# A graph network on one core: layer one's lane keys as one-hots from ScalarE instead of VectorE

## The chip, the cores and the metric

The kernel runs on one core of one Trainium2 chip. The metric is device time in microseconds (us) of one execution; three runs of the kernel before gave 2624.18, 2627.43 and 2629.19 us, so its median is 2627.43 us. The engines are called as in the profile: PE is TensorE (PEld its weight loads), DVE is VectorE, ACT is ScalarE, POOL is GpSimd, SP is SyncE.

## What is computed

Two layers of attention over the same graph of 3125 nodes and 100000 edges, with edges sorted by their destination. The change is in the edge loop of the first layer, which computes this part of the reference:

```python
K = (h @ Wk).reshape(n, H, DH)          # n = 3125, H = 8, DH = 16
V = (h @ Wv).reshape(n, H, DH)
score = jnp.einsum('ehd,ehd->eh', K[src], Q[dst]) / np.sqrt(DH)
score = jnp.exp(jnp.clip(score, -5.0, 5.0))
m = V[src] * score[:, :, None]
wV = jax.ops.segment_sum(m, dst, num_segments=n)
z = jax.ops.segment_sum(score, dst, num_segments=n)
```

## The kernel before

The program runs stages one after the other: it loads and orders the edges, computes node values, runs layer one's edges (`edges0`), the nodes between the layers (`nodes1`) and layer two's edges (`edges1`). Only `edges0` is changed.

Nodes are cut into 25 blocks of 125. Edges are cut into items of up to 128 edges that all go to one block, an edge to a partition; an item's edge knows its destination as a place 0 to 124 in the block, its lane. A step of `edges0` takes four items (G = 4, so GP = 512 edges), and there are 202 steps (808 items). Buffers go round in rings: the gathered rows `kv`, the key rows `rows`, the one-hots `oh` and the messages `msg` have four places, `oht`, `prod`, `score` and `clip` two, and PE's expansion has a single bank of PSUM.

What a step n does, and on which engine:

- POOL, `gather` (L1193): four indirect DMAs bring the K and V rows of the source nodes of 4 x 128 edges. It waits for the indices (`idx_ready`, made by ACT) and for the messages of step n - 4 (`msg_ready`), whose buffer it reuses.
- SP, `load` (L1204): the 512 lanes of step n, in float16, broadcast to all 128 partitions (`rows`). It waits until the lane keys of step n - 4 are made (`onehot_t`). Behind its last load stand four stores of tables for layer two (`it.store`, L877 to L885).
- DVE, `onehots` (L1254): `oht`, the one-hot with lanes on partitions and edges along the row: 1 where the edge's lane equals the partition's number (`net.part1`). bf16, one tensor_scalar over 128x512.
- PE, `expand` (L1303): twelve bf16 matmuls of `oht` with the three bf16 parts of the queries; this copies each edge's query from its block. It waits for `onehot_t` and for the product of step n - 1, which frees the bank.
- DVE, `scores` (L1260, L1263, L1266): product of expanded queries and gathered K, sums over the 16 values of a head, clipping. It waits for the expansion and for the gathered rows.
- ACT, `exps` (L1223): the exponential of the clipped scores.
- DVE, `messages` (L1271): V times the exponentials.
- ACT, `onehots` (L1230, L1235): `oh`, the one-hot with edges on partitions: for each of four items the absolute distance of the lane numbers from the edge's own lane (`apart`, Abs with a bias for each partition), then Relu(1 - distance) over 128x512.
- PE, `add` (L1313, L1315): float32 matmuls of `oh` with messages and exponentials, added up in PSUM for each block.

The order on an engine's queue is written out by hand. DVE's step n: keys of n, scores of n - 1, messages of n - 2, and in the first 72 steps one operation of the plan for layer two (`pieces`, lines 904 to 1022), over up to 128x1024 values. ACT's step n: one-hots of n, wait for the gathered rows of n, copy of the indices for step n + 4 (L1241), exponentials of n - 1. PE's step n: expansion of n, addition of n - 2. Loops after the first turns are hardware loops over four steps.

Of the kernel before, what the change touches and what calls it, by code (L numbers as in the profile page):

```python
# [18 lines left out]
ALU = mybir.AluOpType  # L19
ACT = mybir.ActivationFunctionType  # L20
AX_X = mybir.AxisListType.X
PE = mybir.EngineType.PE
F32, BF16, F16, I32 = mybir.dt.float32, mybir.dt.bfloat16, mybir.dt.float16, mybir.dt.int32

P = 128
# [20 lines left out]
GP = G * P  # L46
# [46 lines left out]
def over_turns(eng, steps, step, peeled=1):  # L93


    turns = steps // RING
    for n in range(RING * peeled):
        step(n, n % RING, n // RING)
    with eng.Fori(peeled, turns) as turn:
        for s in range(RING):  # L100
            step(turn * RING + s, s, turn)
    for n in range(turns * RING, steps):
        step(n, n % RING, turns)
# [38 lines left out]
def there(n):  # L142

    return not isinstance(n, int) or n >= 0
# [8 lines left out]
def cols(start, size):  # L153
    return bass.ds(start, size)


def spread(ap, shape):
    return ap.broadcast_to(shape)
# [6 lines left out]
def build(nc, a, out):  # L165
    with ExitStack() as ctx:
# [45 lines left out]
        with ExitStack() as early:  # L212
            def held(name, shape, dt):
                return early.enter_context(nc.sbuf_tensor(name, shape, dt))

            net.h = held("h", [P, NB, D], F32)
            net.rho_rows = held("rho_rows", [P, L1.cols, P], F32)
            net.src_rows = held("src_rows", [P, L1.cols, P], F32)
            with ExitStack() as first:
                def held0(name, shape, dt):  # L220
                    return first.enter_context(nc.sbuf_tensor(name, shape, dt))

                net.w_qkv0 = held0("w_qkv0", [P, 3 * D], F32)
                with nc.sbuf_tensor("raw", [P, JT, KW, P], I32) as raw:
                    run(start, raw)
                run(sort_edges)
                net.local0 = held0("local0", [P, L0.cols * P], F32)
                net.src0 = held0("src0", [P, L0.cols * P], I32)
                net.blocks0 = held0("blocks0", [1, L0.cols * P], I32)
                net.own1 = held0("own1", [P, L1.cols, KW, P], I32)  # L230
                net.next1 = held0("next1", [P, L1.cols, P], I32)
                net.base1 = held0("base1", [P, L1.cols], F32)
                q0 = held0("q0", [P, NB * 3 * D], BF16)
                run(nodes0, q0)
                run(edges0, q0)
            run(nodes1)
# [17 lines left out]
def sems(nc, stage, *names):  # L254

    return [nc.alloc_semaphore(f"{stage}_{x}") for x in names]
# [895 lines left out]
def edges0(net, q0):  # L1152
# [3 lines left out]
    nc = net.nc  # L1156
    Z = NB * D
    LAST = L0.steps - 1
    with ExitStack() as ctx:
        def sb(name, shape, dt):  # L1160
            return ctx.enter_context(nc.sbuf_tensor(name, shape, dt))
# [6 lines left out]
        rows_loaded = sems(nc, "m0", *[f"rows_loaded{s}" for s in range(RING)])  # L1168
        kv = sb("kv", [P, RING, G, 2 * D], F32)
        idx = sb("idx", [P, RING, G], I32)  # L1170
        rows = sb("rows", [P, RING, GP], F16)
        oht = sb("oht", [P, 2, GP], BF16)
# [4 lines left out]
        msg = sb("msg", [P, RING, G, D + H], F32)  # L1177
        qe = net.psum[:, 7 * BANK:8 * BANK]
        apart = sb("apart0", [P, G, P], F32)
        distances, = sems(nc, "m0", "distances")  # L1180
        it = Derive(net, ctx)
        PEELED = 18
        block = ctx.enter_context(nc.Block())
# [1 line left out]
        @block.gpsimd  # L1185
        def _(pool):
            def gather(n, s, turn):
                pool.wait_ge(idx_ready, n + 1)
                if there(n - RING):
                    pool.wait_ge(msg_ready, n - (RING - 1))  # L1190
                settle(pool, passed_pool)
                for i in range(G):
                    pool.indirect_dma_start(kv[:, s, i, :], None, net.kv0,  # L1193
                                            bass.IndirectOffsetOnAxis(ap=idx[:, s, i:i + 1], axis=0))\
                        .then_inc(gathered[s], 16)

            over_turns(pool, L0.steps, gather)
# [16 lines left out]
        @block.scalar  # L1214
        def _(act):
            for s in range(RING):
                act.copy(idx[:, s, :], net.src0[:, s * G:(s + 1) * G]).then_inc(idx_ready, 1)

            it.floats(act)

            def exps(m, s):
                act.wait_ge(clipped, m + 1)
                act.activation(msg[:, s, :, D:D + H], clip[:, s % 2, :].rearrange("p (g h) -> p g h", h=H),  # L1223
                               ACT.Exp, scale=1.0 / 4).then_inc(exp_ready, 1)

            def onehots(n, s):
                if there(n - 1):
                    act.wait_ge(onehot, n)
                for i in range(G):
                    act.activation(apart[:, i, :], net.lane[:, :], ACT.Abs, bias=net.local0[:, cols(n * G + i, 1)],  # L1230
                                   scale=-1.0).then_inc(distances, 1)
                if there(n - RING):
                    act.wait_ge(added, n - (RING - 1))
                act.wait_ge(distances, n * G + G)
                act.activation(oh[:, s, :, :], apart[:, :, :], ACT.Relu, bias=net.ones[:, 0:1], scale=-1.0)\  # L1235
                    .then_inc(onehot, 1)

            def step(n, s, turn):
                onehots(n, s)
                act.wait_ge(gathered[s], (turn + 1) * (16 * G))  # L1240
                act.copy(idx[:, s, :], net.src0[:, cols(n * G + TURN, G)]).then_inc(idx_ready, 1)  # L1241
                if there(n - 1):
                    exps(n - 1, (s - 1) % RING)

            over_turns(act, L0.steps, step)
            exps(LAST, LAST % RING)

        @block.vector
        def _(dve):
            def onehots(n, s, turn):  # L1250
                dve.wait_ge(rows_loaded[s], (turn + 1) * 16)
                if there(n - 2):
                    dve.wait_ge(queries, n - 1)
                dve.tensor_scalar(oht[:, s % 2, :], rows[:, s, :], net.part1[:, 0:1], None, ALU.is_equal)\  # L1254
                    .then_inc(onehot_t, 1)

            def scores(m, s, turn):
                dve.wait_ge(queries, m + 1)
                dve.wait_ge(gathered[s], turn)
                dve.tensor_tensor(prod[:, s % 2, :].rearrange("p (g d) -> p g d", d=D), kv[:, s, :, 0:D],  # L1260
                                  qe.rearrange("p (g d) -> p g d", d=D), ALU.mult).then_inc(prod_ready, 1)
                dve.wait_ge(prod_ready, m + 1)
                dve.tensor_reduce(score[:, s % 2, :], prod[:, s % 2, :].rearrange("p (g d) -> p g d", d=DH),  # L1263
                                  AX_X, ALU.add).then_inc(score_ready, 1)
                dve.wait_ge(score_ready, m + 1)
                dve.tensor_scalar(clip[:, s % 2, :], score[:, s % 2, :], -5.0 * 4, 5.0 * 4, ALU.max, ALU.min)\  # L1266
                    .then_inc(clipped, 1)

            def messages(m, s):
                dve.wait_ge(exp_ready, m + 1)  # L1270
                dve.tensor_tensor(msg[:, s, :, 0:D].rearrange("p g (h d) -> p g h d", d=DH),  # L1271
                                  kv[:, s, :, D:2 * D].rearrange("p g (h d) -> p g h d", d=DH),
                                  spread(msg[:, s, :, D:D + H].unsqueeze(3), [P, G, H, DH]), ALU.mult)\
                    .then_inc(msg_ready, 1)

            def step(n, s, turn):
                onehots(n, s, turn)
                if there(n - 1):
                    scores(n - 1, (s - 1) % RING, (turn + 1 if s else turn) * (16 * G))
                if there(n - 2):  # L1280
                    messages(n - 2, (s - 2) % RING)
                if isinstance(n, int):
                    next(pieces, None)

            pieces = it.derive(dve)
            over_turns(dve, L0.steps, step, peeled=PEELED)
            assert next(pieces, None) is None
            scores(LAST, LAST % RING, (LAST // RING + 1) * 16 * G)
            for m in (LAST - 1, LAST):
                messages(m, m % RING)  # L1290
# [1099 lines left out]
```

## Time and profile before

| | |
|---|---|
| median of the runs | 2627.43 us |
| the profiled execution | 2633.79 us, span 2631.9 us |
| busy in the span | PE 79%, POOL 66%, DVE 64%, ACT 46% |
| layer one's edge loop | some 118 to 1178 us of the span |
| gathers of layer one | 808, busy 794.1 us on POOL |
| mean granted clock of PE | 0.648 of full speed |

How to read it: a row of the profile gives a group of instructions by line and engine, its operands as output<-inputs, its count, and its duration. In the timeline the first number is the start in us from the start of the span, the second the time that the group took, and brackets hold the idle time of the engine just before it with what ended it ("issue" is idle time for which the profile shows no wait). The arrival of gathered rows can be read from the start of the product on DVE (L1260), where it waited for the DMA.

### The profile page before, as it was taken

The page shows a single profiled execution, that of the slowest core. Times are in us where ns is not written, and L with a number is a line of the kernel's source. Part 1 is how long each engine was busy: PE and PEld are TensorE (multiplying, and loading weights), DVE is VectorE, ACT ScalarE, POOL GpSimd, SP SyncE. Part 2 cuts the span into 40 slices and gives each one's busy share as a digit, 9 for nine tenths or more (in the row PEclk, how much of TensorE's full clock was granted, in tenths as well). Part 3 has the DMA queues.
Part 4 walks back from the last instruction along what each step waited for, and adds up shares of the span by engine and source line. Part 5 has one row for each costly group of instructions (what it writes and reads, how often), then busy time and mean ns, then how long its engine had stood idle before and what let it go on. Part 6 is the DMA issues. An engine that isn't in the chain of part 4 may idle for free. (4 is left out here: it accounts for less than half of the span.)

```text
span 2631.9 us, 54805 instructions
## 1 busy us (share of the span) xinstructions
PE 2066.1 (79%) x11784; PEld 1689.5 (64%) x11785; DVE 1673.5 (64%) x3742; ACT 1202.4 (46%) x3809; POOL 1726.8 (66%) x1795
## 2 busy tenths in 40 slices
PE   2389989999999999976484777777778877778774
PEld 1188888988899999975243555555555555555543
DVE  3476765444444444446685777777777777777764
ACT  2244444444444444425663445444444454444453
POOL 1477777777777777740007777777777777777771
PEclk9655555555555555558696667767777677777776
DMA  3544444444444444462399766666666666666651
GB/s 86 147 126 124 123 122 120 130 129 130 129 130 129 129 129 129 130 117 21 115 332 302 198 160 157 157 159 159 159 155 160 160 157 160 157 160 158 156 122 36
DMA packets 278674, 378.97 MB, mean 144 GB/s; under 512 B 70988, under 2 KB 216169, under 8 KB 278619
## 3 DMA queue, kind: packets, MB, share of 16 engines
q0 software_dynamic: 84816, 235.59, 34.4%
q1 hardware_dynamic: 190218, 140.94, 20.0%
q10 hardware_dynamic: 3588, 1.84, 0.3%
q8 instruction: 21, 0.34, 0.1%
q14 instruction: 31, 0.25, 0.0%
HBM read 320.87 MB, written 57.33 MB: 144 GB/s over the span
## 5 line engine op out<-in xcount | busy, mean ns | idle before, releaser
L1879 POOL DMA_INDIRECT kv_<-kv,idx_ x912 | 878.5, 963 | 478.3 <-issue 264.7
L1193 POOL DMA_INDIRECT kv<-kv,idx x808 | 794.1, 983 | 278.8 <-issue 238.4
L1313 PE MATMUL psum<-msg,oh 128*128 128x128 f32 x1616 | 616.8, 485 | 43.0 <-issue 42.0
L2274 PE MATMUL psum<-q,oht_ 128*128 x2736 | 363.9, 257 | 214.1 <-DVE prod_ L2107 188.2
L2274 PEld LDWEIGHTS psum<-q,oht_ 128*128 128x128 bf16 x2736 | 263.2, 104 | 339.9 <-issue 275.9
L1313 PEld LDWEIGHTS psum<-msg,oh 128*128 128x128 f32 x1616 | 430.0, 325 | 66.6 <-issue 66.4
L1260 DVE TENSOR_TENSOR prod<-kv,psum 128x512 f32<-128x512 f32 x202 | 138.9, 688 | 469.7 <-DMA kv<-kv,idx 461.4
L1315 PEld LDWEIGHTS psum<-msg,oh 128*128 128x128 f32 x1616 | 435.0, 328 | 0.0
L2306 PE MATMUL psum<-msg_,oh_ 128*48 128x144 f32 x1824 | 349.7, 357 | 18.2 <-ACT oh_ L2058 14.5
L1315 PE MATMUL psum<-msg,oh 128*128 128x8 f32 x1616 | 346.8, 288 | 0.0
L1303 PE MATMUL psum<-q,oht 128*128 x2424 | 310.6, 298 | 35.8 <-DVE prod L1260 34.1
L2306 PEld LDWEIGHTS psum<-msg_,oh_ 128*48 128x48 f32 x1824 | 268.5, 156 | 105.8 <-issue 71.2
L1303 PEld LDWEIGHTS psum<-q,oht 128*128 128x128 bf16 x2424 | 267.5, 134 | 64.6 <-issue 39.7
L1241 ACT COPY idx<-src 128x4 int32 (+1 forms) x202 | 39.0, 193 | 572.0 <-DMA kv<-kv,idx 572.0
L1999 ACT COPY idx_<-src 128x4 int32 (+1 forms) x228 | 43.8, 192 | 528.3 <-DMA kv_<-kv,idx_ 527.9
L2107 DVE SCALAR_TENSOR_TENSOR prod_<-kv_,psum 128x512 f32<-128x512 f32 x228 | 156.2, 685 | 190.9 <-DMA kv_<-kv,idx_ 138.6
L1230 ACT ACTIVATE apart<-lane,local 128x128 f32<-128x128 f32 x808 | 257.8, 389 | 10.4 <-issue 10.4
L2053 ACT ACTIVATE apart<-lane,rho 128x48 f32<-128x48 f32 x912 | 229.1, 323 | 0.0
L2112 DVE TENSOR_REDUCE score_<-prod_ 128x32 f32<-128x512 f32 x228 | 156.4, 686 | 7.8
L2018 ACT COPY out_<-psum 48x576 f32<-48x576 f32 x228 | 143.5, 630 | 19.5 <-PE psum L2306 10.6
L2158 DVE TENSOR_TENSOR msg_<-kv_,psum 128x512 f32<-128x512 f32 x228 | 150.1, 679 | 3.5 <-ACT msg_ L2011 3.2
L1235 ACT ACTIVATE oh<-apart,ones 128x512 f32<-128x512 f32 x202 | 145.8, 722 | 8.2 <-PE psum L1315 1.7
(325 smaller groups left out, 2412.3 us busy)
## 6 DMA issues: line engine op xcount, KB each, us to landing
rows_<-key_rows SPq DMA_DIRECT2D x228, 128.0 KB
rows<-local_rows SPq DMA_DIRECT2D x202, 128.0 KB, 3.4
table<-out_ SPq DMA_DIRECT2D x228, 78.8 KB
kv<-qkv SPq DMA_DIRECT2D x25, 660.0 KB
kv_<-kv,idx_ POOLq DMA_INDIRECT x912
kv<-kv,idx POOLq DMA_INDIRECT x808
q_parts<-q_parts SPq DMA_DIRECT2D x25, 480.0 KB
q<-q_parts SPq DMA_DIRECT2D x25, 480.0 KB, 8.9
```

The source lines that it names most:

```text
L1193: pool.indirect_dma_start(kv[:, s, i, :], None, net.kv0, bass.IndirectOffsetOnAxis(ap=idx[:, s, i:i + 1], axis=0))\
L1230: act.activation(apart[:, i, :], net.lane[:, :], ACT.Abs, bias=net.local0[:, cols(n * G + i, 1)], scale=-1.0).then_inc(distances, 1)
L1303: last = pe.matmul(qe[:, i * D:(i + 1) * D], oht[:, s % 2, i * P:(i + 1) * P], q0[:, cols(blocks[i] * (3 * D) + part * D, D)], start=(part ...
L1313: pe.matmul(net.psum[:, cols(blocks[i] * D, D)], oh[:, s, i, :], msg[:, s, i, 0:D], start=False, stop=False, skip_group_check=True)
L1315: last = pe.matmul(net.psum[:, cols(blocks[i] * H + Z, H)], oh[:, s, i, :], msg[:, s, i, D:D + H], start=False, stop=False, skip_group_che ...
L1879: pool.indirect_dma_start(kv[:, s, i, :], None, net.kv1, bass.IndirectOffsetOnAxis(ap=idx[:, s, i:i + 1], axis=0))\
L2053: act.activation(apart[:, i, :], net.lane[:, 0:LANES], ACT.Abs, bias=net.rho[:, cols(m * G + i, 1)], scale=-1.0).then_inc(distances, 1)
L2107: dve.scalar_tensor_tensor(out=prod[:, o, :].rearrange("p (g d) -> p g d", d=D), in0=kv[:, s, :, 0:D], scalar=DH ** -0.5, in1=ps[:, 0:BANK ...
L2112: dve.tensor_reduce(score[:, o, :], prod[:, o, :].rearrange("p (g d) -> p g d", d=DH), AX_X, ALU.add).then_inc(score_ready, 1)
L2158: dve.tensor_tensor(msg[:, j, :, 0:D].rearrange("p g (h d) -> p g h d", d=DH), kv[:, s, :, D:2 * D].rearrange("p g (h d) -> p g h d", d=DH ...
L2274: last = pe.matmul(ps[:, i * D:(i + 1) * D], oht[:, o, i * P:(i + 1) * P], q1[:, cols(groups[i] * (3 * D) + part * D, D)], start=(part == ...
L2306: last = pe.matmul(ps[0:LANES, at:at + ROW], oh[:, j, i, :], msg[:, j, i, :], start=True, stop=True)
```

## The change

ACT makes the lane keys. It takes the absolute difference of each loaded lane from its partition's number into a new float32 tile `off` (Abs, scale -1, bias `part1`), then Relu(1 - off) into `oht`. Both are activations of 128x512. They stand at the start of ACT's step n, ahead of its own one-hots. A new semaphore, `offs`, orders the second behind the first; `off` is used again once the keys of step n - 1 are made, and `oht` once the expansion of n - 2 is done. DVE's tensor_scalar and its waits are gone. SP and PE wait for `onehot_t` as before, which ACT now raises.

```diff
@@ edges0 @@
         apart = sb("apart0", [P, G, P], F32)
-        distances, = sems(nc, "m0", "distances")
+        off = sb("off0", [P, GP], F32)
+        distances, offs = sems(nc, "m0", "distances", "offs")
...
+            def keys(n, s, turn):
+                act.wait_ge(rows_loaded[s], (turn + 1) * 16)
+                if there(n - 1):
+                    act.wait_ge(onehot_t, n)
+                act.activation(off[:, :], rows[:, s, :], ACT.Abs, bias=net.part1[:, 0:1], scale=-1.0)\
+                    .then_inc(offs, 1)
+                if there(n - 2):
+                    act.wait_ge(queries, n - 1)
+                act.wait_ge(offs, n + 1)
+                act.activation(oht[:, s % 2, :], off[:, :], ACT.Relu, bias=net.ones[:, 0:1], scale=-1.0)\
+                    .then_inc(onehot_t, 1)
+
             def step(n, s, turn):
+                keys(n, s, turn)
                 onehots(n, s)
...
         @block.vector
         def _(dve):
-            def onehots(n, s, turn):
-                dve.wait_ge(rows_loaded[s], (turn + 1) * 16)
-                if there(n - 2):
-                    dve.wait_ge(queries, n - 1)
-                dve.tensor_scalar(oht[:, s % 2, :], rows[:, s, :], net.part1[:, 0:1], None, ALU.is_equal)\
-                    .then_inc(onehot_t, 1)
-
...
             def step(n, s, turn):
-                onehots(n, s, turn)
                 if there(n - 1):
```

## Rows read from the trace of the kernel before

**Rows 1.** The page, part 1: busy us, share of the span and instructions by engine.
```profile
PE 2066.1 (79%) x11784; PEld 1689.5 (64%) x11785; DVE 1673.5 (64%) x3742; ACT 1202.4 (46%) x3809; POOL 1726.8 (66%) x1795
```
**Rows 2.** By window: us; PE, PEld, DVE, ACT, POOL busy (count); PE clock, DMA share, GB/s.
```profile
300.00:490.00 190.00, 171.59 (x989) 161.00 (x988) 118.54 (x218) 79.67 (x249) 146.74 (x142) 0.52 0.46 123
700.00:900.00 200.00, 190.83 (x1098) 182.06 (x1098) 96.44 (x200) 90.05 (x280) 151.85 (x159) 0.50 0.49 129
```
**Rows 3.** Timeline of POOL: start us, us, operation [idle before and its end].
```profile
601.99 1.07 POOL L1193 DMA_INDIRECT kv<-kv,idx  x1 [0.30 <-issue]
...
607.13 0.95 POOL L1193 DMA_INDIRECT kv<-kv,idx  x1 [0.30 <-issue]
```
**Rows 4.** The gathers of 490 to 1132 us: duration ns min/median/max, first and last start.
```profile
L1193 POOL DMA_INDIRECT kv<-kv,idx x507: 942/947/1405, 490.2 to 1131.1; - x169
```
**Rows 5.** Groups by line, gathers of 118 to 490 and 490 to 1132 us: busy us, mean ns.
```profile
L1193 POOL DMA_INDIRECT kv<-kv,idx x280 | 285.9, 1021 | 112.9 <-issue 82.6 <-ACT idx L1217 27.9 <-ACT idx L1241 1.2
...
L1193 POOL DMA_INDIRECT kv<-kv,idx x507 | 487.7, 962 | 154.5 <-issue 144.7 <-DVE msg L1271 9.1 <-ACT idx L1241 0.6
```
**Rows 6.** Timeline of DVE, two steps from 600 us.
```profile
600.03 0.69 DVE L1260 TENSOR_TENSOR prod<-kv,psum 128x512 f32<-128x512 f32 x1 [4.16 <-DMA kv<-kv,idx]
...
601.47 0.22 DVE L1266 TENSOR_SCALAR clip<-score 128x32 f32<-128x32 f32 x1
601.57 0.68 DVE L1271 TENSOR_TENSOR msg<-kv,msg 128x512 f32<-128x512 f32 x1
602.17 0.35 DVE L1254 TENSOR_SCALAR oht<-rows,part 128x512 bf16<-128x512 f16 x1
603.52 0.69 DVE L1260 TENSOR_TENSOR prod<-kv,psum 128x512 f32<-128x512 f32 x1 [1.01 <-DMA kv<-kv,idx]
...
610.05 0.69 DVE L1260 TENSOR_TENSOR prod<-kv,psum 128x512 f32<-128x512 f32 x1 [4.05 <-DMA kv<-kv,idx]
```
**Rows 7.** Timeline of all engines, in the stage in which DVE also plans.
```profile
398.56 1.22 DVE L1006 TENSOR_TENSOR l_w<-l_words,l_mine 128x1024 f32<-128x1024 f32 x1
398.71 1.89 POOL L1193 DMA_INDIRECT kv<-kv,idx  x1 [0.30 <-DVE msg L1271]
```
**Rows 8.** Timeline of POOL and of DVE at 656 us.
```profile
656.34 1.08 POOL L1193 DMA_INDIRECT kv<-kv,idx  x1 [0.30 <-issue]
...
656.25 0.35 DVE L1254 TENSOR_SCALAR oht<-rows,part 128x512 bf16<-128x512 f16 x1
```
**Rows 9.** Timeline of ACT, a step from 600 us.
```profile
600.05 0.19 ACT L1241 COPY idx<-src 128x4 int32 x1 [4.38 <-DMA kv<-kv,idx]
...
600.28 1.27 ACT L1230 ACTIVATE apart<-lane,local 128x128 f32<-128x128 f32 x4
601.59 0.72 ACT L1235 ACTIVATE oh<-apart,ones 128x512 f32<-128x512 f32 x1
```
**Rows 10.** Timeline of PE, a step from 600 us.
```profile
600.97 1.71 PE L1303 MATMUL psum<-q,oht 128*128 x12 [1.25 <-DVE prod L1260]
603.01 0.79 PE L1313 MATMUL psum<-msg,oh 128*128 128x128 f32 x2 [0.34 <-issue]
...
606.44 1.44 PE L1303 MATMUL psum<-q,oht 128*128 x12
```
**Rows 11.** The row loads of 490 to 1132 us, from issue to landing.
```profile
DMA to landing us min/median/max: 3.0/3.4/3.7
```
**Rows 12.** Timeline of SP's queue: two row loads.
```profile
602.69 0.33 SPq L1204 DMA_DIRECT2D rows<-local_rows  x1
...
606.18 0.33 SPq L1204 DMA_DIRECT2D rows<-local_rows  x1
```
**Rows 13.** Timeline of DVE at the loop's end.
```profile
1132.21 0.35 DVE L1254 TENSOR_SCALAR oht<-rows,part 128x512 bf16<-128x512 f16 x1
...
1136.41 0.69 DVE L1260 TENSOR_TENSOR prod<-kv,psum 128x512 f32<-128x512 f32 x1 [3.85 <-DMA kv<-kv,idx]
...
1150.76 0.69 DVE L1260 TENSOR_TENSOR prod<-kv,psum 128x512 f32<-128x512 f32 x1 [11.86 <-DMA kv<-kv,idx]
```

## The prediction

> **What bounds the kernel now.** I read the page first, then the stages of the loop, then the gathers alone, then single steps in order of time. The page shows no engine full over the span: PE 79%, POOL 66%, DVE 64%, ACT 46% [rows 1]. The changed loop is layer one's: 202 steps between 118 and 1178 us, each with four gathers on POOL. Its DVE is busy 62% of the time from 300 to 490 us, where it also plans, and 48% from 700 to 900 us, ACT 42 to 45%, PE 90 to 95% at a granted clock of 0.50 to 0.52, which is the 1.2 GHz level [rows 2].
>
> POOL is what never rests. Gathers start every 1.25 us: 0.95 us of work and 0.30 us of issue, with nothing that it waits for [rows 3]; four make 5.01 us a step. From 490 to 1132 us 507 gathers pass in 641 us, 5.06 us a step. So POOL's own work is 99% of that stage, and what is above it is in gathers that take longer than the median of 0.947 us [rows 4]. Their sum, from the mean durations [rows 5]: 280 x (1.021 - 0.947) = 20.7 us before 490 us, in 70 steps (0.30 each), and 507 x (0.962 - 0.947) = 7.6 us after, in 127 steps (0.06 each).
>
> What stretches them is seen by laying DVE beside POOL. The gather of 601.99 takes 1.07 us; DVE's message product ran from 601.57 to 602.25, and the gather ended 0.82 us after it [rows 3, 6]. Before 490 us the same happens with the planning operations that DVE does once a step there: L1006 ends at 399.78, and the gather that began at 398.71 ends 0.82 us later, after 1.89 us [rows 7]. A gather seems to need something of DVE's about 0.13 us after its start, and a gather that starts inside a blocking DVE operation waits for its end. Of the stretched gathers after 490 us, 32 end 0.82 us behind a message product (5.6 us together) and 32 behind the one-hot on DVE, L1254 (2.7 us together), one of them that of 656.34, which ends at 657.42 behind a one-hot that ended at 656.60 [rows 8]; before 490 us 32 end behind a planning operation (17.9 us) and 18 behind messages or one-hots (2.5 us). Product and reduction (L1260, L1263) are passed without a stretch.
>
> **What is removed from DVE.** 202 times 0.35 us [rows 6]. DVE waits 4.2 us and 1.0 us for the gathered rows in turn, so its own time is hidden. Its effect on POOL is at most the 2.7 us above, directly. The Trainium skill has a rule here (SBUF — State Buffer, Who interferes with whom): a tensor_scalar can run in a mode that holds the port pair shared with GpSimd and so keeps descriptors from being written. The trace agrees in kind; by that rule alone the sum would be -3 us. It also says that a product with both inputs in SBUF contends only with GpSimd's reads; the message product here does stretch gathers, and it stays.
>
> **What is added to ScalarE.** Two activations of 128x512 a step. The Relu of that shape takes 0.72 us [rows 9]; an Abs of that size isn't in the trace, the Abs of 128x128 is (1.27 us for four); by the width I take 0.72 us, between 0.6 and 0.9 us. ACT's step goes from 2.26 us (600.05 to 602.31) [rows 9] to 3.75 us, with some 0.2 us more at the loop's end. The step has 5.06 us. So ACT stays under the bound with 1.1 us to spare; that slack covers all 202 x 1.45 = 293 us, and without it a step would be as long as ACT's. The Trainium skill (ScalarE: Activation LUTs, Rules for kernel authors) wants Relu on VectorE; its 280 ns + 0.833 ns per element gives 0.71 us, an estimate next to the row's 0.72.
>
> **What moves.** DVE made the keys of step n+1 ahead of its wait for the rows of step n. ACT makes them behind its wait for those rows, the index copy and the exponential, for its queue is in order. With the rows' arrival at 0: copy and exponential to 0.25, Abs to 1.0, Relu to 1.73 us [rows 9]. PE's expansion of n+1 waited for the product on DVE and started 0.94 us after the arrival (600.97 against 600.03) [rows 6, 10]; now it can start at 1.73 + 0.25 = 1.98 us, 1.0 us later. Behind it on PE is the addition of n-1. A PE step is 1.44 to 1.71 us for the expansion and 3.43 us for the addition (603.01 to 606.44) [rows 10], at most 4.87 us if nothing is waited for, so PE also stays below 5.06; it idled 1.25 us ahead of the expansion of 600.97, and such a pause in every second step takes up most of the delay. Product n needs expansion n, which ends at 1.98 + 1.71 = 3.7 us after arrival n-1: before the next arrival if that is 5 us away, 0.2 us late if it is 3.5.
>
> POOL waits for the index copy of n-4 and the messages of n-4. The messages end 4.9 us or more ahead of the group's first gather (at 602.25 for the group that starts at 607.13 [rows 3, 6]), so a delay of 1 us there is covered.
>
> **The row loads are what I think decides.** SP loads the keys of n+4 when the keys of n are done, 128 KB that land after 3.0 to 3.7 us [rows 11]. The load issued at 606.18 lies on the last gather of a group, which ended at 606.83 (0.30 us ahead of the gather of 607.13) and whose rows came at 610.05: 3.2 us later, 3.9 us after the load's issue. The group whose last gather ended at 601.69 (0.30 us ahead of 601.99) had its next load 1.0 us later and arrived after 1.83 us, at 603.52 [rows 3, 6, 12]. So a load issued from about 1 us before to 1 us behind the end of a group's last gather makes the group arrive 3.9 us after the load. So far the load goes out 2.66 us after a product's start; with the keys done at 1.73 us it goes out at about 1.9 us. The lags L between last gather and arrival alternated 1.83 and 3.2. Then L' = 1.9 + 3.9 - (5.01 - L) = L + 0.79 for as long as the load hits: 1.83, 2.62, 3.4, 4.2, and back.
>
> Gathers need DVE 0.43 us after the last gather's end and each 1.25 us on: 2.94, 4.19, 5.44. Clip and message product block from L + 1.44 to L + 2.22 [rows 6]. L = 1.83 blocks 3.27 to 4.05 and meets none; 2.62 blocks 4.06 to 4.84 and costs 0.65 us; 3.4 blocks to 5.63 and costs 0.19; 4.2 costs none. Over four steps 0.84, or 0.21 a step; after a stretch the next gathers are late against the arrivals that the loads set, which takes some of it back. I take 0.15 us in place of 0.06. The ends are none at all, and the mean of a random phase: 0.78 x 0.78 / (2 x 1.25) = 0.24 us a step.
>
> Sum: late stage (0.15 - 0.06) x 127 = +11.4 us, ends -7.6 and +23. Early stage: planning operations of 1.22 us keep colliding; I take no change, ends -3 (what followed messages or one-hots) and, by a random phase, 1.22 x 1.22 / 2.5 = 0.60 in place of 0.30 a step, +21. Tail: the stores behind the last load start when the keys of step 197 are made, 5.6 us later than now (product 196 at 1136.41 plus 1.73, against 1132.56 [rows 13]); they held the rows of one group back until 1150.76 [rows 13]. One step fewer of 5.1 us is then left, against 5.6 us and one wait for keys of 1.0: +1.5 us, ends -3 and +4. Together +13 us: from the profiled execution's 2633.8 to 2647, and from the median of 2627.4, 6.4 us below it, to 2640.
>
> **The rivals.** (a) Faster: the message product no longer meets a gather's start, for instance because L stays at 1.83 and 4.2. Then the late 7.6 us and early 2.5 us go, the tail stays: -9, 2619. It decides if blocked time in the mean of the steps falls below 0.06 us. For it: the present phase shows that L = 1.83 meets nothing. Against: with loads nearer to the product, L = 1.83 can't follow itself. The rule on the shared port pair (the Trainium skill, SBUF — State Buffer, Who interferes with whom) points this way. (b) Nothing moves: the loads hit as before, L alternates, one-hots' 2.7 us are lost again elsewhere: 2628. For it: POOL's floor of 5.01 us is untouched. (c) PE becomes the bound: if each expansion is held by its keys, PE's step is 1.71 + 3.43 + 0.1 = 5.24 us against 5.06: +0.18 x 127 = +23, with the tail 2652. For it: PE is busy 95%. Against: a late PE finds its keys ready and needs only 4.87 us.
>
> **How the numbers follow.** Forecast (more stretched gathers) 0.36; (a) 0.24; (b) 0.26; (c) 0.14. A measurement of this kernel tells about 0.2%, 5 us, from no change. Forecast and (c) are slower, except 0.03 of the forecast: slower 0.47; (b) and that: same 0.29; faster 0.24. The forecast's own range is 2633 to 2655; the range over the cases takes in (a) with its tail's end and (c) with some of the early stage, 2614 to 2660.
>
> **What would show it.** Keys on ACT of 0.72 us twice, done 1.7 to 1.8 us after the arrival; expansions 2.0 us after it where PE was idle; POOL still every 5.0 us with 0.30 us between gathers; its mean gather after 490 us 0.985 (forecast), 0.947 (a), 0.962 (b); stretched ones ending 0.82 us after a message product. POOL waiting for messages would show (c). I am wrong if ACT's step is over 5 us, if the loads set no arrival, or if the one-hot did more to POOL than the 2.7 us.

## The result, and the profile after

The changed kernel took 2638.76 us (median of 5 runs, 2635.93 to 2645.33) against 2627.43 us (5 runs, 2624.17 to 2629.19): a ratio of 1.0052, with an interval of 1.0035 to 1.0069. It is slower, by more than the 0.2% that can be told from no change. Its profiled execution took 2645.33 us with a span of 2643.5 us, 11.5 us above the profiled execution before. Both profiled executions are long for their kernel (2633.79 us where five runs gave at most 2629.19, and the longest of the five here), so their difference can be read, but terms of one or two us in it can't be held against the medians.

A group below is the four gathers of one step, and a gather is stretched where it takes longer than the 0.947 us of the median.

The page, part 1, as in [rows 1]:
```profile
PE 2078.5 (79%) x11784; PEld 1693.5 (64%) x11785; DVE 1615.1 (61%) x3540; ACT 1467.5 (56%) x4213; POOL 1741.3 (66%) x1795
```
DVE lost 58 us of work and ACT gained 265 us, as meant. POOL has the same 1795 instructions and is busy 14.5 us longer: that is the result. By window, with the columns of [rows 2]:
```profile
300.00:490.00 190.00, 175.38 (x986) 162.65 (x985) 107.63 (x184) 126.52 (x319) 147.05 (x142) 0.51 0.45 122
700.00:900.00 200.00, 187.34 (x1091) 178.07 (x1092) 84.42 (x156) 139.13 (x351) 152.50 (x157) 0.52 0.47 128
```
In 200 us POOL now passes 157 gathers instead of 159. The granted clock is at the same level. The gathers by stage, 118 to 490 and 490 to 1132 us, as in [rows 5]:
```profile
L1194 POOL DMA_INDIRECT kv<-kv,idx x280 | 288.7, 1031 | 110.8 <-issue 81.6 <-ACT idx L1218 25.8 <-DVE msg L1278 2.4
...
L1194 POOL DMA_INDIRECT kv<-kv,idx x498 | 490.7, 985 | 151.7 <-issue 148.0 <-DVE msg L1278 1.8 <-ACT idx L1255 1.8
```
The mean gather after 490 us rose from 0.962 to 0.985 us. The idle time between gathers is the 0.30 us of issue as before, and messages hold POOL up for 1.8 us in all. A step near 600 us, DVE first, then POOL, ACT, PE and SP:
```profile
602.57 0.69 DVE L1267 TENSOR_TENSOR prod<-kv,psum 128x512 f32<-128x512 f32 x1 [3.18 <-DMA kv<-kv,idx]
604.11 0.68 DVE L1278 TENSOR_TENSOR msg<-kv,msg 128x512 f32<-128x512 f32 x1
607.91 0.69 DVE L1267 TENSOR_TENSOR prod<-kv,psum 128x512 f32<-128x512 f32 x1 [3.12 <-DMA kv<-kv,idx]
609.46 0.69 DVE L1278 TENSOR_TENSOR msg<-kv,msg 128x512 f32<-128x512 f32 x1
613.84 0.69 DVE L1267 TENSOR_TENSOR prod<-kv,psum 128x512 f32<-128x512 f32 x1 [3.69 <-DMA kv<-kv,idx]
...
603.02 0.95 POOL L1194 DMA_INDIRECT kv<-kv,idx  x1 [0.30 <-issue]
604.27 1.34 POOL L1194 DMA_INDIRECT kv<-kv,idx  x1 [0.30 <-issue]
...
609.67 1.30 POOL L1194 DMA_INDIRECT kv<-kv,idx  x1 [0.30 <-issue]
...
602.82 0.70 ACT L1243 ACTIVATE off<-rows,part 128x512 f32<-128x512 f16 x1
603.56 0.72 ACT L1248 ACTIVATE oht<-off,ones 128x512 bf16<-128x512 f32 x1
604.18 1.26 ACT L1231 ACTIVATE apart<-lane,local 128x128 f32<-128x128 f32 x4
605.48 0.72 ACT L1236 ACTIVATE oh<-apart,ones 128x512 f32<-128x512 f32 x1
...
610.14 1.08 PE L1309 MATMUL psum<-q,oht 128*128 x7
...
604.45 0.33 SPq L1205 DMA_DIRECT2D rows<-local_rows  x1
...
610.18 0.33 SPq L1205 DMA_DIRECT2D rows<-local_rows  x1
```
The gather of 604.27 takes 1.34 us and ends at 605.61, 0.82 us behind the message product that ended at 604.79. The gather of 609.67 does the same behind that of 609.46. Both are the last of their groups, and a row load was issued before either ended: 604.45 against 605.61, 610.18 against 610.97. Their rows arrive 2.30 and 2.87 us after the gather's end, where 1.85 us is the shortest that recurs.

What ended the waits of the product, 490 to 1132 us (us in all, times, longest):
```profile
DVE prod L1267 <- DMA kv<-kv,idx: 324.7, 106, 4.0
DVE prod L1267 <- PE psum L1309: 38.3, 18, 3.1
```
Before, all of these waits ended with the rows. Now 18 ended with PE's expansion. The loop's end, as in [rows 13], SP's queue and DVE:
```profile
1151.15 0.42 SPq L877 DMA_DIRECT2D flag_rows<-l_flags  x1
...
1156.34 0.69 DVE L1267 TENSOR_TENSOR prod<-kv,psum 128x512 f32<-128x512 f32 x1 [5.16 <-DMA kv<-kv,idx]
1167.26 0.69 DVE L1267 TENSOR_TENSOR prod<-kv,psum 128x512 f32<-128x512 f32 x1 [8.69 <-DMA kv<-kv,idx]
```

Where the 11.5 us between the two profiled executions lie, by the starts of gathers and of the last addition on PE:

| stretch | before | after | difference |
|---|---|---|---|
| first gather to group 72 (with planning) | 381.5 | 384.8 | +3.3 |
| group 72 to group 196 | 628.1 | 639.4 | +11.3 |
| group 196 to the last addition | 49.8 | 49.3 | -0.5 |
| the rest (its head and all that follows) | | | -2.6 |

### The profile page after: what moved, and what is told of

The parts are those of the page before. It is cut to its first block and busy times, and to the rows that moved or that the text cites. A ratio compares the mean times of both kernels' runs of the same rounds, so it can differ in the third digit from the quotient of the medians.

```text
span 2643.5 us, 55092 instructions
## 1 busy us (share of the span) xinstructions
PE 2078.5 (79%) x11784; PEld 1693.5 (64%) x11785; DVE 1615.1 (61%) x3540; ACT 1467.5 (56%) x4213; POOL 1741.3 (66%) x1795
## 5 line engine op out<-in xcount | busy, mean ns | idle before, releaser
L1194 POOL DMA_INDIRECT kv<-kv,idx x808 | 809.0, 1001 | 274.6 <-issue 241.7
L1267 DVE TENSOR_TENSOR prod<-kv,psum 128x512 f32<-128x512 f32 x202 | 138.9, 687 | 544.5 <-DMA kv<-kv,idx 496.1
L1248 ACT ACTIVATE oht<-off,ones 128x512 bf16<-128x512 f32 x202 | 145.8, 722 | 6.8
```

Of the source, the lines that this page charges most:

```text
L1194: pool.indirect_dma_start(kv[:, s, i, :], None, net.kv0, bass.IndirectOffsetOnAxis(ap=idx[:, s, i:i + 1], axis=0))\
```

## The experiments

My theory (L in the expectations): the change moves SP's row loads in time; a load that lies on a group's last gather makes its rows late; the late rows put DVE's message product on the next gathers' starts, and POOL waits there. The rivals: ScalarE's new work, or the expansion that it delays, slows something by itself (W in the expectations; E2, E3, E5); and POOL isn't held by the message product at all (E6).

All runs, each against the kernel before on the same chip (median 2626.71 us beside E1, E2, E4 and E6; 2627.59 us beside E3, E5 and E7; 2626.54 us beside E8 and E9). The ratio, not the difference to 2627.43 us, is what compares them. "Lag" is the time from the end of a group's last gather to the product on DVE, at 10, 50 and 90% of the steps 80 to 189 where given with three values:

| | us | ratio [interval] | mean gather before/after 490 us | lag, us |
|---|---|---|---|---|
| before | 2627.43 | | 1.021 / 0.962 | 1.85 and 3.2 in turn |
| after | 2638.76 | 1.0052 [1.0035, 1.0069] | 1.031 / 0.985 | 2.13, 2.47, 3.16 |
| E1 | 2642.45 | 1.0061 [1.0046, 1.0076] | 1.029 / 0.984 | 2.05, 2.34, 3.09 |
| E2 | 2626.48 | 1.0005 [0.9996, 1.0015] | 1.018 / 0.955 | as before |
| E3 | 2618.52 | 0.9962 [0.9949, 0.9974] | 1.011 / 0.945 | 1.75 to 1.95 |
| E4 | 2615.44 | 0.9945 [0.9923, 0.9967] | 1.007 / 0.947 | 1.77 to 1.97 |
| E5 | 2613.58 | 0.9944 [0.9929, 0.9959] | 1.016 / 0.946 | 1.70 to 2.05 |
| E6 | 2620.01 | 0.9973 [0.9962, 0.9984] | 1.015 / 0.946 | 1.92, 2.63, 3.20 |
| E7 | 2623.67 | 0.9986 [0.9975, 0.9996] | 1.017 / 0.952 | as before |
| E8 | 2616.77 | 0.9962 [0.9947, 0.9976] | 0.982 / 0.958 | as before |
| E9 | 2609.68 | 0.9941 [0.9928, 0.9955] | 0.979 / 0.946 | 1.74 to 2.12 |

**E1: the loads alone.** DVE keeps the lane keys; only the row loads also wait for ACT's distances, which puts them where the change puts them.

```diff
@@ the kernel before, load @@
                     sp.wait_ge(onehot_t, n - (RING - 1))
+                    sp.wait_ge(distances, n * G - (RING - 1) * G)
```


> The kernel before, keys on VectorE; only SP's row loads move: each also waits for the four Abs of step n - 4 on ScalarE, so it goes out some 1.65 us after a product instead of 2.66 us after the one ahead of it. Theory L (the loads set when gathered rows arrive, and so which gathers meet a message product): lags between last gather and arrival lose their alternation of 1.9 and 3.2 us and spread between 1.9 and 3.5, the mean gather of 490 to 1132 us rises from 0.962 to 0.98 us or more, and the time to 2637 to 2655 us. Rival W (what costs is ScalarE's added work, or the expansion that now starts later on PE): neither is here, so 2627 us and a mean gather of 0.962.

It is as slow as the changed kernel, and its gathers are stretched as much. Of 490 to 1132 us:
```profile
L1193 POOL DMA_INDIRECT kv<-kv,idx x499 | 490.9, 984 | 152.0 <-issue 145.9 <-DVE msg L1272 4.6 <-ACT idx L1242 1.5
```
74 gathers end 0.82 us behind a message product, 17.8 us together. Nothing of the computation was moved. When a load goes out is enough for the whole loss.

**E2: ScalarE's work alone.** The kernel before, with the two new activations at the start of ACT's step, on zeros and into a tile that nobody reads; all else is as it was.

```diff
@@ the kernel before, on ACT @@
+            def twice(n, s):
+                act.activation(off[:, :], still[:, :], ACT.Abs, bias=net.part1[:, 0:1], scale=-1.0)\
+                    .then_inc(offs, 1)
+                act.wait_ge(offs, 2 * n + 1)
+                act.activation(spare[:, s % 2, :], off[:, :], ACT.Relu, bias=net.ones[:, 0:1], scale=-1.0)\
+                    .then_inc(offs, 1)
+                act.wait_ge(offs, 2 * n + 2)
             def step(n, s, turn):
+                twice(n, s)
                 onehots(n, s)
```


> The kernel before, with an Abs and a Relu of 128x512 more at the start of each step of ScalarE, on a tile of zeros and into a tile that nobody reads: ScalarE's work of the change without its order. Theory L: 2627 us within 4, alternating lags as before, mean gather 0.962 us. Rival W: if ScalarE's 1.45 us a step cost something by themselves, 2636 us or more.

```profile
L1196 POOL DMA_INDIRECT kv<-kv,idx x510 | 487.0, 955 | 155.3 <-issue 146.2 <-DVE msg L1283 9.1
```
1.45 us more work a step on ACT costs nothing that can be told (an interval of 0.9996 to 1.0015), and the lags still go in turn as before. ACT's slack covers it.

**E3 and E4: the changed kernel with the loads out of the way.** E3 lets each load wait for the one-hots on ACT as well, 3.9 us after the product (602.65 to 606.57) instead of 1.88 us.

```diff
@@ the kernel after, load @@
                     sp.wait_ge(onehot_t, n - (RING - 1))
+                    sp.wait_ge(onehot, n - (RING - 1))
```


> The changed kernel; only SP's row loads move: each also waits for ScalarE's own one-hot of step n - 4 (its Relu into oh), so it goes out some 3.9 us after a product instead of 1.9 us, near 1 us behind the last gather's end when the lag is 1.85 us. Keys stay on ScalarE, expansions stay late. Theory L: the load misses the last gather in most steps, lags go back to 1.8 to 2.1 us, the mean gather after 490 us to 0.95 us, the time to 2638 - 20 - 5 = 2613 us, below both kernels. Rival W (the late expansion on PE costs something of its own): 2620 us or more with the same gathers.

E4 leaves the loads where they are and makes them small: from the fifth step on they fill one partition, so the other partitions keep old lanes and the output isn't the reference's.

```diff
@@ the kernel after, load @@
-                sp.dma_start(rows[:, s, :], net.local_rows[cols(n * GP, GP)].partition_broadcast(P))\
+                few = 1 if there(n - RING) else P
+                sp.dma_start(rows[0:few, s, :], net.local_rows[cols(n * GP, GP)].partition_broadcast(few))\
```


> The changed kernel; from the fifth step on a row load brings only one partition of 128, so that the keys of the other partitions are those of earlier steps (the loads' traffic is left out). Theory L: nothing delays the arrivals, all lags near 1.85 us, the message product meets no gather after 490 us, the mean gather there falls from 0.985 to 0.95 us; what stays is the planning operations' part of the early stage. 2638 - 20 - 6 = 2612 us. Rival W: ScalarE's work and the late expansion are unchanged, so 2638 us.

E3's products, its gathers and a load near 600 us, and in a fence of its own the group of its gathers of 490 to 1132 us:
```profile
602.65 0.69 DVE L1268 TENSOR_TENSOR prod<-kv,psum 128x512 f32<-128x512 f32 x1 [2.79 <-DMA kv<-kv,idx]
604.18 0.69 DVE L1279 TENSOR_TENSOR msg<-kv,msg 128x512 f32<-128x512 f32 x1
607.68 0.69 DVE L1268 TENSOR_TENSOR prod<-kv,psum 128x512 f32<-128x512 f32 x1 [2.81 <-DMA kv<-kv,idx]
...
603.63 0.95 POOL L1194 DMA_INDIRECT kv<-kv,idx  x1 [0.31 <-issue]
604.88 0.94 POOL L1194 DMA_INDIRECT kv<-kv,idx  x1 [0.30 <-issue]
606.13 0.95 POOL L1194 DMA_INDIRECT kv<-kv,idx  x1 [0.30 <-issue]
...
606.57 0.33 SPq L1206 DMA_DIRECT2D rows<-local_rows  x1
```
```profile
L1194 POOL DMA_INDIRECT kv<-kv,idx x514 | 485.9, 945 | 156.6 <-issue 155.9 <-DVE msg L1279 0.6
```
E4, the gathers of the same stretch:
```profile
L1194 POOL DMA_INDIRECT kv<-kv,idx x514 | 486.6, 947 | 156.6 <-issue 155.4 <-DVE msg L1279 1.2
```
In E3 the group's last gather ends at 605.82, the load goes out 0.75 us behind it, and the rows arrive 1.86 us after the gather. The step shown is 5.03 us long, the median of the steps from 100 to 189 is 5.00 us, and they are alike. The message product of 604.18 ends at 604.87, just ahead of the gather of 604.88, and meets no start. With no large load at all (E4) the lag is the same. So the two lags of the kernel before were never a property of the gathers: one of them was the load's. E3 came out between the 2613 us expected and the 2620 us or more that W asked for, with the gathers that L expected; E5 takes this up.

Over steps 76 to 195, sorted by where the load nearest in time was issued, with the lag of those steps:

| | load before the end of the last gather | lag | load behind it | lag |
|---|---|---|---|---|
| before | 60 steps, by 0.40 to 0.91 us | 2.66 to 3.69 | 60, by 0.31 to 1.33 us | 1.76 to 1.96 |
| after | 96 steps, by 0.11 to 1.41 us | 2.03 to 3.55 | 24, from 0.09 us before to 0.72 us behind | 1.82 to 2.60 |
| E3 | none | | 120, by 0.66 to 1.14 us | 1.75 to 1.95 |

In the 24 steps of the changed kernel 17 products began within 0.35 us of the expansion's end, so PE, not the gather, set most of those lags.

**E5: the change without what it costs.** ACT makes the keys of step n + 1 right behind its one-hots of step n, ahead of its wait for the rows; the keys of step 0 come before the loop.

```diff
@@ the kernel after, on ACT @@
             def step(n, s, turn):
-                keys(n, s, turn)
                 onehots(n, s)
+                if not isinstance(n, int) or n < LAST:
+                    keys(n + 1, (s + 1) % RING, turn if s < RING - 1 else turn + 1)
                 act.wait_ge(gathered[s], (turn + 1) * (16 * G))
...
+            keys(0, 0, 0)
             over_turns(act, L0.steps, step)
```


> The changed kernel with ScalarE's keys made one step ahead: keys of n + 1 behind the one-hots of n and in front of the wait for the gathered rows of n, as VectorE did. Loads go out some 3.9 us after a product, as in the run with late loads, and no expansion waits for its keys. Theory L: the same 2613 us within 4 as with late loads, since the delay of the expansion is hidden; PE's waits for keys gone. Rival W: 5 us or more below the run with late loads.

```profile
L1194 POOL DMA_INDIRECT kv<-kv,idx x515 | 487.0, 946 | 156.8 <-issue 154.7 <-DVE msg L1280 2.1
```
It is faster than both kernels, by 0.56% than before. Its keys are done ahead of the rows, so PE never waits for them, and its loads go out 4.2 us after a product (599.58 to 603.77). It differs from E3 in the place of the keys, and the gathers are the same; the medians are 5 us apart with intervals that overlap, and the last addition starts at 1166.9 us in the one and at 1166.7 us in the other. These two profiled executions are each the longest of their six runs, E5's 6.9 us above its median and E3's 1.2 us above, so equal traces don't settle it. Whether the late expansions as such cost anything stays open; it is some 5 us by these runs, give or take as much.

**E6 and E7: what holds a gather.** The message product is replaced by an operation over as many values that reads only one tile from SBUF: a sum over an axis of one value. It leaves the exponentials out of the messages. E6 does this in the changed kernel, E7 in the kernel before.

```diff
@@ on DVE, messages @@
-                dve.tensor_tensor(msg[:, s, :, 0:D].rearrange("p g (h d) -> p g h d", d=DH),
-                                  kv[:, s, :, D:2 * D].rearrange("p g (h d) -> p g h d", d=DH),
-                                  spread(msg[:, s, :, D:D + H].unsqueeze(3), [P, G, H, DH]), ALU.mult)\
+                dve.tensor_reduce(msg[:, s, :, 0:D], kv[:, s, :, D:2 * D].unsqueeze(3), AX_X, ALU.add)\
```


> The changed kernel with the message product replaced by a sum over an axis of one value, which copies V and reads one tensor instead of two (the weighting by the exponentials is left out). Same size, some 0.6 to 0.7 us, same waits. Theory L, and that the second operand in SBUF is what blocks a gather: lags spread as in the changed kernel, but no gather ends 0.82 us behind a message; mean gather after 490 us 0.947 to 0.95; 2638 - 20 - 10 = 2608 us. Rival: any long operation of VectorE holds a gather up, then 2638 us.

> The kernel before, keys on VectorE, with the message product replaced by the copy of V that reads one tensor (the weighting by the exponentials is left out). Theory L: stretched gathers behind messages go, those behind the one-hot of VectorE stay (2.7 us and perhaps some more, as gathers now reach it unshifted): mean gather after 490 us 0.952 to 0.958, the time 2627 - 5 - 2 = 2620 us. If the one-hot of VectorE were the main cause, 2625 us or more.

E6, then E7, the gathers of 490 to 1132 us:
```profile
L1194 POOL DMA_INDIRECT kv<-kv,idx x514 | 486.0, 946 | 156.6 <-issue 146.2 <-DVE msg L1278 6.1 <-ACT idx L1255 4.3
```
```profile
L1193 POOL DMA_INDIRECT kv<-kv,idx x511 | 486.6, 952 | 155.6 <-issue 149.6 <-DVE msg L1271 5.5 <-ACT idx L1241 0.6
```
In E6 the lags stay spread as in the changed kernel (1.92 to 3.20 us), so the operation still falls on gathers' starts, and none is stretched: 0.985 goes to 0.946 us. So it is the message product that holds POOL. The kind of operation changed with it, but the trace of the changed kernel has a comparison for that: the product of queries and K (L1267) is also a TENSOR_TENSOR over 128x512, with one of its inputs in PSUM. Over all 202 steps it was still running 0.14 us after the start of 91 gathers that had begun 0.09 to 0.55 us behind its start, and none of them took over 0.96 us (that of 603.02, inside the product of 602.57, is one). For the message product there are 101 that began 0.03 to 0.53 us behind its start, and each ended 0.81 to 0.83 us behind its end. That its second input in SBUF is the reason is the likeliest reading; it isn't the only thing that holds a gather, since the one-hot on DVE, with one input, does too. In E7 the messages' share is gone too, and 36 gathers that end behind DVE's one-hot are left, 3.5 us together. E7's mean gather is the one expected (0.952 us), its time of 2623.67 us is between the 2620 us of L and the 2625 us of the rival. E6 was expected at 2608 us and came out at 2620: the late stage gave all that it had, the early stage 4 us instead of 10, since there the planning operations hold POOL still (some 18 us of stretch against 14 in the changed kernel). That explains half of the miss; the rest is open.

**E8 and E9: the early stage.** A small sum ahead of each planning operation moves it by some 0.3 us in the first 72 steps: E8 in the kernel before, E9 on top of E5.

```diff
@@ on DVE, in step @@
                 if isinstance(n, int):
+                    if n < RING * PEELED:
+                        dve.tensor_reduce(idle[:, n:n + 1], net.ones[:, :], AX_X, ALU.add)
                     next(pieces, None)
```


> The kernel before with the same small sum ahead of each planning operation and nothing else. Early lags are 1.9 us there too, so theory L expects the early stretch to fall from 20 us to 7 or so, the late stage as before: 2627 - 13 = 2614 us. Rival: 2627 us or a little more.

> Keys one step ahead on ScalarE, as in the run with keys ahead, and in the first 72 steps a small sum on VectorE (128x128 to one column, some 0.3 us, one operand) between the message product and the planning operation. Planning operations now begin at about lag + 2.15 + 0.3 = 4.3 us behind the last gather instead of 4.0, just behind the 4.19 us at which a gather needs the read path. If theory L holds for them too, most of the 20 us of stretch before 490 us goes: mean gather there from 1.016 to 0.97 us or less, time 2613.6 - 13 = 2600 us. If planning operations cost by their length, 2613 us or a little more.

E8, then E9, the gathers of 118 to 490 us:
```profile
L1194 POOL DMA_INDIRECT kv<-kv,idx x289 | 283.9, 982 | 114.6 <-issue 83.8 <-ACT idx L1218 26.9 <-DVE msg L1272 3.4
```
```profile
L1195 POOL DMA_INDIRECT kv<-kv,idx x291 | 284.8, 979 | 114.5 <-issue 85.0 <-ACT idx L1219 26.1 <-DVE msg L1281 2.1
```
An added operation that computes nothing of use makes the kernel before 0.4% faster: the mean gather of that stage falls from 1.021 to 0.982 us. E9's gathers fall as far, from 1.016 to 0.979 us, and its median of 2609.7 us is the lowest of all, but it was expected at 2600 and can't be told from E5 by the ratios. In the traces the first 72 groups take 369.7 us in E9 and 380.0 us in E5, so the early stage did give its 10 us; why the medians are only 4 us apart stays open.

## Why the prediction was right, and where it wasn't

2640 us was forecast and 2638.76 measured, and the case that came is the one held likeliest. Its path is the one that the runs show: the loads move, the rows come late, and message products stretch more gathers. That the total agrees to 1.2 us is luck: the early stage came 2.8 us above its term and the tail 2.0 us below, the rest of the program differs by -2.6 us where nothing was forecast, and the late stage's 0.15 us a step was picked below the 0.21 of its own ladder. Step by step:

- **The bound.** POOL's own work, not PE, ACT or DVE. Confirmed: 0.30 us between gathers in both kernels, and every run's late stage follows its mean gather (the idle time between the gathers of groups 72 to 196 is 151.1 us before and after).
- **ScalarE.** Abs 0.70 us and Relu 0.72 us, keys done 1.71 us after the arrival (604.28 against 602.57; forecast 1.73). ACT's step 3.61 us (602.59 to 606.20; forecast 3.75). E2 showed that it is free. The Trainium skill (ScalarE: Activation LUTs, Rules for kernel authors) would keep Relu on VectorE; here E5, with it on ScalarE, is 0.56% faster than the kernel before. No run had DVE's one-hot with the loads at E5's time, so what ScalarE's part in that is isn't separated from the loads'.
- **The late stage.** Forecast 0.15 us a step above the floor and a mean gather of 0.985; measured 498 x (0.985 - 0.947) = 18.9 us, 0.15 a step, and 0.985. From group 72 to 196 that made +11.3 us, forecast +11.4. 66 gathers end 0.82 us behind a message product (19.7 us; the others lie a little under the median); behind a one-hot on DVE none, before 32.
- **The ladder behind that number came otherwise.** Forecast was: a load hits from 1 us before to 1 us behind the last gather's end, rows 3.9 us after it, lags of 1.83, 2.62, 3.4, 4.2. Measured: a load hits when it is issued before the end, none from 0.31 us behind (second table of the experiments); the rows came 3.27 to 4.0 us after loads issued 0.75 us or more ahead of the end, half of them within 3.6 us (604.45 to 607.91 is 3.46, 610.18 to 613.84 is 3.66). With 3.6 the lag grows by 1.9 + 3.6 - 5.0 = 0.5 us a step, and a lag over 3.1 puts the next load behind the end. So lags run from 2.1 to 3.5 and fall back, and 4.2, the step that was to cost nothing, does not occur. The steps that cost less than forecast made up for it:

| lag in steps 76 to 195 | before: steps, stretched by messages | after |
|---|---|---|
| under 2.0 us | 60, none | 8, 1 gather, 0.0 us |
| 2.0 to 2.8 us | 4, none | 84, 55 gathers, 17.1 us |
| over 2.8 us | 56, 29 gathers, 4.9 us | 28, 9 gathers, 1.7 us |

  A lag of 2.0 to 2.8 us costs 0.20 us a step, not the 0.65 taken for 2.62; over 2.8 us 0.06, not 0.19.

  Within the middle band nearly all is between 2.0 and 2.5 us: 61 steps, 54 gathers, 16.8 us; in the 23 steps from 2.5 to 2.8 us one gather is stretched, by 0.3 us. So the rung of 2.62, which carried 0.65 of the ladder's 0.84 us, costs nothing. Two things were wrong in it. Clipping was counted as blocking, and no gather that had only clipping in its way was stretched. And a gather is held only where it begins behind the message product's start: 24 gathers met a message product 0.13 us after their start and weren't held, and all of them had begun between 0.04 us behind that product's start and 0.13 us ahead of it. The message product starts 1.54 us behind the arrival and the fourth gather behind the last one's end begins some 4.05 us after it (3 x 1.25 + 0.30), so with a lag over 2.5 us the gather goes first.

  The load was mis-sized by 0.3 us and the cost of a rung by a factor of three, and 70% of the steps are in the middle band instead of a quarter. The number agreed in part because these errors work against each other.
- **PE's expansion.** Forecast: 2.0 us after the arrival where PE was idle; measured 2.23 us (610.14 against 607.91). Forecast: ready before the next arrival, 0.2 us late only if that came after 3.5 us. That was too small: 18 products waited for it, and 21 steps with a lag of 2.0 to 2.8 us had their product within 0.35 us of the expansion's end. These hold 5.2 of the 17.1 us above. So the late keys do help to place the message product, which the prediction left out; but E1, with no keys moved, loses as much.
- **Early stage.** Taken as no change; 280 x 0.084 = 23.5 us against 20.7: +2.8 us. 30 gathers end behind messages (9.6 us), before 15 (2.1 us), while those behind planning operations fell from 18 us to 14. The mechanism of the late stage works there too, and nothing in the trace had excused it.
- **Tail.** Forecast +1.5 us, measured -0.5 us. The stores went out at 1151.15 instead of 1132.98 us, and one group was still held, to 1167.26 us, as forecast. What was left out is that the hold itself, from the first store to those rows, was shorter, 16.1 us instead of 17.8; why isn't known.
- **The rivals.** (a) needed the message product to miss the gathers. The changed kernel doesn't do that; E3 and E5 do, and come to 2618.5 and 2613.6 us where (a) was put at 2619. The rule on the shared port pair (the Trainium skill, SBUF — State Buffer, Who interferes with whom) names the tensor_scalar: its stretches are gone indeed, 2.7 us. It names the product with two inputs in SBUF as well, against GpSimd's reads. The runs agree that such a product holds the gathers, and that a sum (E6) and a product (L1267 in the changed kernel) with one input in SBUF don't; that it is a read of theirs which is held, no run shows. (b) fell, since the loads hit 96 steps in 120 instead of 60. (c) fell: PE is busy 94%, and between 490 and 1132 us it still waits 34 us for ACT's one-hots.

## What to carry to other kernels

Where one queue sets the pace with short operations at a fixed beat, ask of every other engine not only how long it is busy but at what phase: the change took work away from VectorE and made this kernel slower, and an extra wait on a load (E3) or an idle sum (E8) made it 0.4% faster. When work is moved, follow the semaphore it raises to every queue that waits for it; here the load behind it mattered more than the two activations. Put an order that doesn't depend on the late event ahead of the wait for it, as E5 does.

## What the runs showed of the hardware that I had not expected

- A 128 KB load from SP, issued 0.11 us or more before the end of a group's last gather, delays the rows of that gather from 1.75 to 1.96 us to 2.03 to 3.69 us; issued 0.31 us behind it or later it does nothing (before and E3). Loads of one partition do nothing even 0.85 to 1.31 us before the end (1.77 to 1.97 us in all 120 steps, E4).
- A VectorE product with both inputs in SBUF holds a gather that begins behind its start to its own end plus 0.82 us (101 gathers of the changed kernel); a gather that begins with it or ahead of it isn't held, and such a product took up to 0.77 instead of 0.69 us. A sum of the same size with one input doesn't hold gathers (0.985 against 0.946 us, E6), nor does a product with its second input in PSUM (91 gathers).
- The order settles by itself into a rhythm: two lags in turn before, a ramp of 0.5 us a step after, one even step of 5.0 us in E3. Sending the load 0.9 us earlier behind the product (1.75 us in E1, 2.66 us before) turned the first into the second.
